# Three portions of expert blocks, a first table in PSUM, and work moved from the last scan slot into the first blocks

## The edit

The blocks get three portions instead of two: blocks 0 to 27 from the counts of five tiles, 28 to 43 from those of seven, 44 to 69 from all eight. The first table's small arrays lie in PSUM in part (`slot_tab8`), its first operation moves into the slot before, and the number of blocks given to each expert is kept for the next portion (`blocks_given`, `more_given`). Four of tile 5's eight scatters move behind blocks 0 to 3. TensorE's last sum over states moves from ahead of block 0 into it, and the transpose of block 0's rows moves ahead of the router's logits. What runs beside the blocks is laid out anew over 38 blocks. The diff, cut to its core:

```diff
-EARLY = 36
-assert EARLY % 4 == 0 and EARLY * 128 <= (TOKENS - 2 * TOK) * TOP - EXPERTS * 127
+BOUNDS = (0, 28, 44, BLOCKS)
+KNOWN = (TILES - 3, TILES - 1, TILES)
+EARLY = BOUNDS[2]
+for _k in range(2):
+    assert BOUNDS[_k + 1] % 4 == 0 and BOUNDS[_k + 1] * 128 <= KNOWN[_k] * TOK * TOP - EXPERTS * 127
...
-        tab8 = [sb(f"tab8{k}", [128, EXPERTS]) for k in range(7)]
+        ones, upto, tmp, used, more = (sb(n, [128, EXPERTS]) for n in ("ones", "upto", "tmp", "used", "more"))
+        tab8 = sb("tab8", [128, 3, EXPERTS])
...
+        slot_tab8 = tuple(psum[:, ROUTE * BANK + 448 + k * EXPERTS:ROUTE * BANK + 448 + (k + 1) * EXPERTS] for k in range(4))
+        block_tab8 = (tab8[:, 0, :], tab8[:, 1, :], tab8[:, 2, :], region)
...
-                          r_chain={}, scatters=(1, 3, 5, 7, 9, 11, 13, 13))
+                          r_chain={}, scatters=(4, 6, 8, 10))
...
-            load(0, 0, None, 16 * (TILES - 2) * CHUNKS * TOP)
+            load(0, 0, None, 16 * KNOWN[0] * CHUNKS * TOP)
...
-            with sp.Fori(1, 7) as j:
+            with sp.Fori(1, BOUNDS[1] // 4) as j:
                 quad(j)
+            sp.wait_ge(scattered, 16 * KNOWN[1] * CHUNKS * TOP)
+            sp.wait_ge(t_ready, 2)
+            quad(BOUNDS[1] // 4)
 
             sp.wait_ge(pad_set, 4)
...
+            quad(BOUNDS[2] // 4 - 1)
             sp.wait_ge(padded, 16 * EXPERTS)
...
-            sp.wait_ge(t_ready, 2)
-            with sp.Fori(EARLY // 4, BLOCKS // 4) as j:
+            sp.wait_ge(t_ready, 3)
+            with sp.Fori(BOUNDS[2] // 4, BLOCKS // 4) as j:
...
-                if 6 <= m < 6 + TOP * CHUNKS:
-                    scatter(TILES - 2, (m - 6) // CHUNKS, (m - 6) % CHUNKS)
-                if 22 <= m < 22 + TOP * CHUNKS:
-                    scatter(TILES - 1, (m - 22) // CHUNKS, (m - 22) % CHUNKS)
+                if m < CHUNKS:
+                    scatter(TILES - 3, 1, m)
+                if 11 <= m < 11 + TOP * CHUNKS:
+                    scatter(TILES - 2, (m - 11) // CHUNKS, (m - 11) % CHUNKS)
+                if 30 <= m < 30 + TOP * CHUNKS:
+                    scatter(TILES - 1, (m - 30) // CHUNKS, (m - 30) % CHUNKS)
...
             def beside(m):
                 if m == 1:
                     relu(SLOTS - 1)
+                elif m == 6:
                     act.wait_ge(r_trx, TILES - 1)
                     act.wait_ge(scattered, 128 * (TILES - 2))
                     staged_rows(TILES - 2, 0)
-                elif m == 2:
+                elif m == 7:
                     staged_rows(TILES - 2, 1)
+                elif m == 8:
                     staged_places(TILES - 2)
-                elif m == 3:
+                elif m == 10:
+                    route_seats(TILES - 2)
+                elif m == 11:
                     lin_bias(SLOTS - 1, 1, k=PRE)
-                elif m == 4:
+                elif m == 13:
                     residual(TILES - 1, k=PRE)
-                elif m == 6:
-                    route_seats(TILES - 2)
+                elif m == 17:
                     route_centred(TILES - 1, k=PRE)
-                elif m == 7:
+                elif m == 18:
                     route_squared(TILES - 1)
...
-                elif m == 12:
+                elif m == 23:
                     route_exp(TILES - 1)
+                elif m == 24:
                     route_htok(TILES - 1, k=PRE)
-                elif m == 17:
+                elif m == 26:
                     act.wait_ge(r_trx, TILES)
                     act.wait_ge(scattered, 128 * (TILES - 1))
                     staged_rows(TILES - 1, 0)
-                elif m == 18:
+                elif m == 27:
                     staged_rows(TILES - 1, 1)
+                elif m == 28:
                     staged_places(TILES - 1)
-                elif m == 21:
+                elif m == 29:
                     route_seats(TILES - 1)
...
+            for m in range(1, 30):
                 turn(m, m % 2)
-            with act.Fori(11, BLOCKS // 2 - 1) as j:
+            with act.Fori(15, BLOCKS // 2 - 1) as j:
...
-                if k == 0 and n in (4, 10, 15, 16, 17):
+                if (k == 0 and n in (4, 10)) or (k < 2 and n in (15, 16, 17)):
                     return
+                nblk, start, here, region_p = slot_tab8 if k == 0 else block_tab8
...
-                    ins = nv.tensor_tensor(nblk, fill[:], region, ALU.subtract)
+                    ins = nv.tensor_tensor(nblk, fill[:], region_p, ALU.subtract)
...
                 elif n == 5:
-                    ins = nv.tensor_tensor_scan(upto, ones, nblk, float(EARLY * k), ALU.mult, ALU.add)
+                    ins = nv.tensor_tensor_scan(upto[:], ones[:], nblk, float(BOUNDS[k]), ALU.mult, ALU.add)
                 elif n == 6:
-                    ins = nv.tensor_tensor(start, upto, nblk, ALU.subtract)
+                    ins = nv.tensor_tensor(start, upto[:], nblk, ALU.subtract)
...
                 elif n == 8:
-                    ins = nv.tensor_scalar(tmp, upto, number, None, ALU.is_gt)
...
+                    ins = nv.tensor_tensor(tmp[:], tmp[:], region_p, ALU.add)
                 elif n == 13:
-                    ins = nv.tensor_tensor(tmp, tmp, here, ALU.mult)
+                    ins = nv.tensor_tensor(tmp[:], tmp[:], here, ALU.mult)
...
-            def first_table(n):
-                if n == 0:
-                    nc.vector.memset(ones, 1.0).then_inc(t_step, 1)
-                    steps[0] += 1
-                elif n <= TABLE_OPS:
-                    table_op(0, n - 1)
-                elif n == TABLE_OPS + 1:
-                    nc.vector.tensor_scalar(used, start, -1.0, float(EARLY), ALU.mult, ALU.add).then_inc(t_step, 1)
-                    steps[0] += 1
-                else:
-                    dve.wait_ge(t_step, steps[0])
-                    nc.vector.scalar_tensor_tensor(out=used, in0=used, scalar=0.0, in1=nblk, op0=ALU.max, op1=ALU.min).then_inc(t_step, 1)
-                    steps[0] += 1
+            def blocks_given(k):
+
+                nblk, start, _, _ = slot_tab8 if k == 0 else block_tab8
+                dve.wait_ge(t_step, steps[0])
+                nc.vector.tensor_scalar(more[:], start, -1.0, float(BOUNDS[k + 1]), ALU.mult, ALU.add).then_inc(t_step, 1)
+                dve.wait_ge(t_step, steps[0] + 1)
+                to = used[:] if k == 0 else more[:]
+                nc.vector.scalar_tensor_tensor(out=to, in0=more[:], scalar=0.0, in1=nblk, op0=ALU.max, op1=ALU.min).then_inc(t_step, 1)
+                steps[0] += 2
+
+            def more_given():
+
+                dve.wait_ge(t_step, steps[0])
+                nc.vector.tensor_tensor(used[:], used[:], more[:], ALU.add).then_inc(t_step, 1)
+                steps[0] += 1
+
+            def table_part(k, n):
+
+                table_op(k, n)
+                if n == 6 and k < 2:
+                    blocks_given(k)
+                if n == TABLE_OPS - 1 and k == 1:
+                    more_given()
...
+            nc.vector.tensor_copy(slot_tab8[3], region)
...
+                    if isinstance(h, int) and h == SLOTS - 2 and i == 12:
+                        table_part(0, 0)
                     if at["table"]:
-                        for n in range(4 * i, 4 * i + 4):
-                            if n < TABLE_OPS + 3:
-                                first_table(n)
+                        for n in range(3 * i + 1, 3 * i + 4):
+                            if n < TABLE_OPS:
+                                table_part(0, n)
                         if i == 8:
                             set_table(0)
...
-                if m < 4:
-                    for n in range(3 + 4 * m, 7 + 4 * m):
+                if m < 8:
+                    for n in range(3 + 2 * m, 5 + 2 * m):
                         route_op(TILES - 2, n)
-                elif m == 5:
+                elif m == 9:
                     for n in range(19, OPS):
                         route_op(TILES - 2, n, counts_in=PRE)
-                elif m == 10:
+                elif 10 <= m < 15:
+                    for n in range(4 * (m - 10), 4 * (m - 10) + 4):
+                        table_part(1, n)
+                elif m == 16:
+                    set_table(1)
+                elif m == 21:
                     route_norm(TILES - 1, k=PRE)
-                elif m == 11:
+                elif m == 22:
                     for n in range(3):
                         route_op(TILES - 1, n, logits_in=PRE)
-                elif 13 <= m < 17:
-                    for n in range(3 + 4 * (m - 13), 7 + 4 * (m - 13)):
+                elif 24 <= m < 28:
+                    for n in range(3 + 4 * (m - 24), 7 + 4 * (m - 24)):
                         route_op(TILES - 1, n)
-                elif m == 20:
+                elif m == 28:
                     for n in range(19, OPS):
                         route_op(TILES - 1, n, counts_in=PRE)
-                elif m == 21:
```

(128 more changed lines are left out.)

## What the kernel has to compute

```python
h = einsum(patches(x), W) + pos_embed                    # 16 x 249 x 128
y = layernorm(h)
for i in range(2):
    dt = softplus(y @ Wdt[i] + bdt[i])
    Bm, Cm = y @ WB[i] + bB[i], y @ WC[i] + bC[i]
    s = linear_scan(exp(dt * A[i]), dt * y * Bm)           # s[l] = a[l] * s[l-1] + b[l]
    y = relu(sum_n(s * Cm) + D_skip[i] * y) @ Wlin[i] + blin[i]
h = h + y @ Wdec + bdec
x = layernorm(h)
vals, idx = top_k(softmax(x @ Wr + br), 2)
for e in range(8):                                        # cw is 0 for experts not chosen
    out += cw[e] * (relu(x @ W1[e] + b1[e]) @ W2[e] + b2[e])
return h + out
```

## Where the time went without the edit

| what | value |
|---|---|
| runs | 723.42 us median (721.98 to 724.17) |
| the profiled execution's own time, and its span | 723.83 us, 722.0 us |
| VectorE, TensorE, GpSimd, ScalarE busy | 596.3, 537.7, 473.6, 406.2 us |
| products of the scans on GpSimd (L469) | 128, 2132 ns each |
| scatters to the queue (L448), stores of results (L482) | 64 of 1295 ns; 36 of 994 and 34 of 999 ns |

### One profiled run, no edit

How to read it: one execution, slowest core, us unless ns; L and a number is a source line. 1 busy time by engine, 2 the same in 40 slices (tenths; PEclk the granted TensorE clock), 3 DMA queues, 4 the chain that set the end, 5 groups by cost and what they waited for, 6 DMA issues and landing times. The chain is left out here.

```text
span 722.0 us, 12448 instructions
## 1 busy us (share of the span) xinstructions
PE 537.7 (74%) x2614; PEld 289.4 (40%) x2615; DVE 596.3 (83%) x1188; ACT 406.2 (56%) x824; POOL 473.6 (66%) x366
## 2 busy tenths in 40 slices
PE   7757576787867877679686677756669989699960
PEld 4212122233223223223232322312258888699960
DVE  3698998999999999999999998899935666266645
ACT  3545464765575567666577554552436566377730
POOL 0175756757699599788869958755824747566650
PEclk8778886987898999896799787865869999899985
DMA  7969586595684857758578485566011223222209
GB/s 173 277 168 245 139 244 151 141 213 146 160 206 111 226 139 193 171 130 219 130 187 209 102 234 124 120 178 148 16 37 52 72 62 89 71 58 60 61 29 349
DMA packets 71622, 105.41 MB, mean 146 GB/s; under 512 B 13977, under 2 KB 65022, under 8 KB 71456
## 3 DMA queue, kind: packets, MB, share of 16 engines
q1 hardware_dynamic: 61376, 91.19, 49.6%
q0 software_dynamic: 7584, 9.21, 4.6%
q10 hardware_dynamic: 2624, 4.58, 1.8%
HBM read 81.18 MB, written 16.02 MB: 135 GB/s over the span
## 5 line engine op out<-in xcount | busy, mean ns | idle before, releaser
L469 POOL TENSOR_TENSOR hc_all<-state_all,C 128x996 f32<-128x996 f32 x128 | 272.7, 2132 | 140.5 <-DVE state_all L1076 97.8
L1076 DVE TENSOR_TENSOR_SCAN state_all<-decay,psum 128x498 f32<-128x498 f32 x256 | 300.5, 1177 | 6.0 <-ACT decay L697 3.9
L697 ACT ACTIVATE decay<-spreadt,acol 128x496 f32<-128x496 f32 x256 | 178.3, 706 | 136.3 <-DMA spreadt<-steps 79.3
L1364 PE MATMUL psum<-S_dx,spreadr 128*128 128x498 f32 x256 | 162.3, 650 | 99.5 <-DVE state_all L1076 56.0
L1055 DVE TENSOR_TENSOR psum<-psum,B 128x498 f32<-128x498 f32 x256 | 168.3, 662 | 13.2 <-PE psum L1364 12.9
L1364 PEld LDWEIGHTS psum<-S_dx,spreadr 128*128 128x128 f32 x256 | 55.5, 220 | 239.5 <-DVE state_all L1076 141.6
L1262 PE MATMUL psum<-hc_all,gath 128*32 128x498 f32 x512 | 87.6, 766 | 21.3 <-POOL hc_all L469 21.1
L448 POOL DMA_INDIRECT queue<-staged,seats x64 | 82.9, 1295 | 16.3 <-issue 11.6
L1442 PE MATMUL psum<-moe_all,hT 128*128 x560 | 78.1, 284 | 2.2 <-issue 1.4
L1432 PE MATMUL psum<-hT 128*128 128x128 f32 x560 | 77.7, 284 | 2.4 <-ACT hT L673 2.0
L1442 PEld LDWEIGHTS psum<-moe_all,hT 128*128 128x128 f32 x560 | 70.5, 198 | 7.0 <-issue 6.9
(11 more groups left out here) (177 smaller groups left out, 640.0 us busy)
## 6 DMA issues: line engine op xcount, KB each, us to landing
spreadt<-steps SPq DMA_DIRECT2D x256, 249.0 KB, 4.8
xg<-queue SPq DMA_DIRECT2D x70, 65.0 KB, 1.9
steps<-dt SPq DMA_DIRECT2D x16, 249.0 KB, 2.8
S_dx<-dx_lo SPq DMA_DIRECT2D x32, 124.5 KB, 2.2
S_dx<-dx_hi SPq DMA_DIRECT2D x30, 124.5 KB, 2.3
moe_all<-w_down SPq DMA_DIRECT2D x8, 320.0 KB, 6.3
moe_all<-w_up SPq DMA_DIRECT2D x1, 2064.0 KB, 7.5
moe_all<-results SPq DMA_DIRECT2D x8, 256.0 KB, 6.6
```

The costliest lines, as they stand in the source:

```text
L469: nc.gpsimd.tensor_tensor(hc_all[:, (i % 8) * TOK:(i % 8 + 2) * TOK].rearrange("p (g n) -> p g n", g=2), state_all[:, i % 4:i % 4 + 2, :], ...
L697: nc.scalar.activation(decay[i % 4][:, :, 1:LENGTH], spreadt[i % AHEAD][:, :, 1:LENGTH], ACT.Exp, scale=acol[:, layer, group(i):group(i) + ...
L1076: nc.vector.tensor_tensor_scan(state[i % 4], decay[i % 4][:].rearrange("p b t -> p (b t)"), bank(DX + i % 4), 0.0, ALU.mult, ALU.add).then ...
L1364: nc.tensor.matmul(bank(DX + i % 4), spreadr[:, g % 8, :], S_dx[par][:, g // 8, :], start=True, stop=True).then_inc(rep_dx, 1)
```

## Measured

The edit saved 0.69% of the run time.

The changed kernel takes 719.01 us (median of five runs, 717.13 to 719.68) against 723.42 us (five runs, 721.98 to 728.36, of the kernel before): ratio 0.9931, 95% interval 0.9911 to 0.9951. It is faster by about 4.4 us; 15 us had been forecast. The profiled execution took 717.13 us, its span is 715.3 us (before: 723.83 and 722.0), so the two traces differ by 6.7 us, somewhat more than the medians.

The account below looks back on a forecast made before the run. VectorE was taken to set the pace in the last slot, TensorE in the blocks (about 1.95 us each where dense) except when waiting for scatters. 723.4 - 5.7 - 6 - 4.5 + 1 = 708 us, range 700 to 717.

Parts of the forecast that it names:

- the price of the four scatters: Blocks 0 to 3: moved scatters make GpSimd's turns 2.8 us, a third table adds small work; about 1 us more.
- strongest way to the other side: GpSimd lags, staging at block 6 and loads at block 28 stall, tiny operations stay 2.1 us: 727 us; slower given 0.04.
- The slot: Last slot: three tiny VectorE table operations fall from about 2.1 to 0.2 us with a PSUM operand; 5.7 us less.
- The gap between slot and blocks: Last scan to first up projection: 8.4 us gap goes, but last sum and product enter block 0; about 6 us less.
- The wait at 577 us: In the blocks: landing wait of 3.99 us goes, staging now eight blocks behind the last scatter; 4 to 5 us less.
- The wait for the last tile: In the blocks, at 618 us before the change: stays, since scatters, table and boundary move together; no gain.

## Afterwards

### Why the prediction was wrong

It said faster, and that came true, but it put the time at 708 us with a range of 700 to 717 and the kernel took 719.01 us. A gain of 15 us was forecast and 4.4 measured. The prediction gave 0.92 to faster.

**Main cause.** The step that failed is the price of the four scatters moved from the last slot to behind blocks 0 to 3. Together with the third table it was put at about 1 us, for GpSimd's longer turns and small work on VectorE and TensorE. The turns were as forecast (2.8 us forecast, 2.8 to 3.0 measured). What the sum left out is that the scatters hold the single staging buffer, the SBUF array from which they read: ScalarE fills it with tile 6 at block 6, and must wait until tile 5's scatters have landed. The last of them was issued at 535.63 us and had landed at 539.65, ScalarE stood 5.92 us, TensorE 5.50 us behind it, and then ran at a granted clock of 0.50 to 0.52 up to 547.3 us. With a second staging buffer and nothing else changed the kernel took 709.36 us instead of 719.01 (ratio to the kernel before 0.9810 instead of 0.9931), and the three intervals between the transposes of blocks 8 to 11 took 8.11 us instead of 16.02. That is 7.9 us in the trace, and by the ratios 1.2% or 8.8 us, most of the 10.6 us by which the gain fell short. The diff held what was needed to see it: the staging at block 6, a wait there for all of tile 5's scatters, and the last of these behind block 3's store. That store comes some five blocks behind TensorE: the last scatter was issued at 535.63 us, when the rows of block 8 had been transposed at 534.60, so nothing of the lead was left for a landing of 4.0 us. I worked this lead out for the staging of tile 7, where it is eight blocks, and not for tile 6. The prediction's strongest way to the other side did name a standstill of staging at block 6 at a slowed clock. It tied this to a second standstill at block 28 and to tiny operations that still last 2.1 us, put the time at 727 us, and gave all outcomes that are not faster 0.08 together; the standstill came alone, and the sum had no term for it.

**The move itself was a loss.** With the four scatters put back in the last slot the kernel took 714.94 us, 4.1 us less than the changed kernel by the medians and 2.3 by the ratios. The move saved 2.9 us at block 1, since GpSimd's last product ended 2.3 us behind the last scan instead of 5.2, and it cost 8.3 us behind block 8.

**The slot: right in size, 3.9 of its 6.25 us by the PSUM operands.** Three tiny table operations that stood still beside GpSimd's products were to give 5.7 us with operands in PSUM. The slot from the start of its first scan to the end of its last took 28.77 us instead of 35.02, 6.25 us less. With the arrays put back in SBUF two operations took 2.08 and 2.12 us again instead of 0.17 and 0.16, each from just after the start of a product of 2.12 us to its end, and the slot took 32.66 us. So the PSUM operands gave 3.9 us. The other 2.4 us came with the table's operations standing in new places, where two and not three of them meet a product: the last of the three took 0.17 us even with both inputs in SBUF, as it followed when the product was over. The four moved scatters had no part in it, as with them back the slot took 28.80 us. The two that stood still in that run differ: `tmp<-tmp,sml` (2.12 us) has two inputs in SBUF, `more<-tab` (2.08 us) a single one. Nor did every tiny operation on SBUF arrays stand still: in the changed kernel the reduction `tab<-tmp` took 0.14 us at 499.51, inside a product that ran from 497.99 to 500.12. Why the ones wait and the other does not, no run shows. Of the slot's gain not all reached the end: with the arrays in SBUF the whole kernel took 720.95 us, 1.9 us more, or 3.8 by the ratios, and in the traces, counted from the slot's first scan, block 69 came only 0.75 us later.

**The gap between slot and blocks: right.** 6 us were forecast. From the last scan's end to the transpose of block 1 it was 10.2 us before and 4.1 after, 6.1 us less: block 0's rows lay ready, and the last sum over states (1.89 us) fell into block 0 as forecast.

**The wait at 577 us: right.** In the kernel before, the staging of the last tile waited there for the landing of tile 6's scatters; this was to give 4 to 5 us. The intervals of blocks 19 to 22 were 4.8 us too long together (against 1.90 us each), and after the change ScalarE's staging of the last tile has no wait on a landing. The routing of that tile, though, moved behind block 22: the changed kernel's lead fell from 14.05 us at block 22 to 6.64 at block 31, which is work that the kernel before had done before that point.

**The wait for the last tile: nearly right.** The wait for the last tile's scatters and for the table made from all eight tiles was taken to stay as it was. Before, blocks 35 to 38 were 9.3 us too long; after the change, blocks 36 to 38 are 5.8 us too long, where the sync engine issues four loads and four paddings one by one ahead of the load of block 36 (10.6 us, from 600.90 to 611.48), and blocks 44 and 45 are 5.3 us too long: 1.8 us more in all. With the paddings issued one group of four blocks later, on top of the second staging buffer, the kernel took 709.85 us, no less than the 709.36 with the buffer alone: GpSimd's turns of 2.9 us set when block 44 can start.

**The sum.** In the traces, from the first scan of the slot on: 6.25 + 6.1 + 4.8 - 7.9 - 1.8 = 7.4 us; measured 5.6 us (7.20 at block 69 less the 1.60 that it was ahead at the slot's start). The 1.8 us between are what is left of the work laid out anew beside the blocks: from block 1 to 8 the changed kernel gains 4.2 us, from block 22 to 35 it loses 6.1, and smaller differences stand beside these; they were not taken apart further. With the second staging buffer the kernel took 709.36 us, 1.4 us from the 708 forecast. That is in part luck: the three gains came to 17.2 us where 16.2 were forecast, and the costs other than the staging buffer to 3.6 us where 1 was.

### What to carry to other kernels

When a transfer is moved later, list everything that waits for its landing, the reuse of its source buffer too, and compare the lead of each in blocks with the issuing engine's real turn and the landing time. Here ScalarE's wait of 5.92 us for a buffer also held back the copies that stand behind it in ScalarE's order, and TensorE, which lives on them, stood 5.50 us. A second buffer in dead memory took the wait away without moving anything (709.36 us instead of 719.01).

Where tiny operations on VectorE last exactly as long as a GpSimd operation that runs beside them, try them with a PSUM operand: here two of them took 0.17 and 0.16 us with one and 2.08 and 2.12 us without.

### What the runs showed of the hardware

An indirect scatter of 124 or 125 rows of 130 numbers kept GpSimd busy for 1.20 to 1.34 us beside the blocks of the changed kernel. The one that ScalarE waited for landed 4.02 us after its start, 2.7 us after GpSimd was done with it; the others in the chains that ended last, of all six kernels, landed 3.8 to 4.0 us after theirs. How the time behind GpSimd's own part divides, the traces do not show.

Single stretches differed by microseconds with the granted clock: blocks 1 to 8, 119 matmuls in either kernel, took 15.71 us at a granted clock of 0.86 in the changed kernel and 14.13 us at 1.00 in the one with the table in SBUF. Behind the stall of 5.50 us a group of eight of TensorE's matmuls took 2.08 us at a granted clock of 0.50, and 1.06 us at 1.00 from 547.3 us on.
